# Splitting the last pair of layer 1 in three of four blocks, and layer 0's products in one instruction

### Which function is being tuned?

```python
def _cin_layer(h, x0, W, b):
    z = jnp.einsum('bhd,bmd->bhmd', h, x0).reshape(bsz, H * M, d)
    out = jnp.einsum('bcd,oc->bod', z, W) + b[None, :, None]
    return jax.nn.relu(out)
e = jnp.stack([tbl_0[ids[:, 0]], ..., tbl_31[ids[:, 31]]], axis=1)   # 1024 x 32 x 64
out0 = _cin_layer(e, e, W0, b0)                    # 128 rows; the first 64 go on
direct1 = _cin_layer(out0[:, :64, :], e, W1, b1)   # 128 rows
z = jnp.sum(jnp.concatenate([out0[:, 64:, :], direct1], axis=1), axis=-1)
h = jnp.concatenate([z, dense_ctx], axis=1)
h = jnp.maximum(h @ W_top1 + b_top1, 0.0)
h = jnp.maximum(h @ W_top2 + b_top2, 0.0)
y = h @ W_top3
```

### What was edited?

The last pair is handled by slot: slot 0 plain as before; slots 1 and 3 rounded by ScalarE, low part by VectorE, product in `full_ps`; slot 2 rounded by ScalarE, low part by GpSimd, product in `prod1`. The low part is multiplied in TensorE's next block. VectorE makes layer 0's products of a block in one instruction of 128 x 2048 in place of two of 128 x 1024. ScalarE's order at the end of a block changes: the rounding of pair 6 comes ahead of layer 0's activation, the copy of `base` ahead of the two others.

```diff
-             (1, 0, BYDVE), (1, 2, POOLED), (1, 4, POOLED), (1, 6, PLAIN)]
+             (1, 0, BYDVE), (1, 2, POOLED), (1, 4, POOLED), (1, 6, None)]
+    LAST = 7
+    LAST_KIND = [PLAIN, BYDVE, POOLED, BYDVE]
+        last_high = sb("last_high", [P, 2, N], fp32r)
+        last_low = sb("last_low", [P, 2, N], fp32r)
...
+            def low_last(t, s):                                    # GpSimd
+                wait_last(pool, last_rounded, t, s)
+                wait_last_before(pool, last_used, t, s, (POOLED, BYDVE))
+                nc.gpsimd.tensor_tensor(last_low[:, :, :], prod1[:, :, :], last_high[:, :, :].bitcast(fp32),
+                                        op=ALU.subtract).then_inc(last_split[s], 4)
...
+                    if LAST_KIND[c % 4] == POOLED:                 # after the five low parts of the block
+                        low_last(t, c % 4)
...
+            def round_last(t, s):                                  # ScalarE
+                wait_last(act, last_made, t, s)
+                wait_last_before(act, last_used, t, s, (POOLED, BYDVE))
+                src = full_ps if LAST_KIND[s] == BYDVE else prod1
+                nc.scalar.activation(last_high[:, :, :], src[:, :, :], ACT.Copy).then_inc(last_rounded[s], 4)
...
+                round_pair(t, 6)
                 if not (known(t) and t == T - 1):
                     relu0(t + 1)
-                round_pair(t, 6)
+                if LAST_KIND[s] != PLAIN:
+                    round_last(t, s)
+                if not (known(t) and t >= T - 2):
+                    copy_base(t + 2, par)
                 if par == 0 and not (known(t) and t == T - 2):
                     round_far(t + 2)
                 if not (known(t) and t == T - 1):
                     relu0_direct(t + 1, (s + 1) % 4)
-                if not (known(t) and t >= T - 2):
-                    copy_base(t + 2, par)
...
+            def all_products0(t, par):                             # VectorE
+                wait(dve, base_ready, t + 1)
+                for pair in range(2):
+                    wait_features(dve, part_of(2 * pair), t, par)
+                wait(dve, prod0_used, Z0 // 2 * t)
+                tile = base[:, :]
+                four_times = bass.AP(tile.tensor, tile.offset, [tile.ap[0], [0, Z0], [1, N]])
+                nc.vector.tensor_tensor(prod0[:, :, :, :].rearrange("p i a n -> p (i a) n"), four_times,
+                                        feat[:, par, 1:1 + Z0, :], op=ALU.mult).then_inc(prod0_ready, Z0 // 2)
...
+            def low_last(t, s):                                    # VectorE
+                wait_last(dve, last_rounded, t, s)
+                wait_last_before(dve, last_used, t, s, (POOLED, BYDVE))
+                nc.vector.tensor_tensor(last_low[:, :, :], full_ps[:, :, :], last_high[:, :, :].bitcast(fp32),
+                                        op=ALU.subtract).then_inc(last_split[s], 4)
...
-                product1(t, par, 0)
-                product1(t, par, 1)
-                if more:
-                    products0(t + 1, 1 - par, 0)
-                product1(t, par, 2)
-                if more:
-                    products0(t + 1, 1 - par, 1)
+                product1(t, s, 0)
+                if LAST_KIND[(s - 1) % 4] == BYDVE and not (known(t) and t == 0):
+                    low_last(t - 1, (s - 1) % 4)
+                product1(t, s, 1)
+                product1(t, s, 2)
+                if more:
+                    all_products0(t + 1, 1 - par)
                 low_part(t, 1)
...
+            def last_by_high(t, s):                                # TensorE
+                wait_last(pe, last_rounded, t, s)
+                for half in range(2):
+                    for weights in (w1_high, w1_low):
+                        nc.tensor.matmul(out1[s % 2][:, :], weights[:, NSP, half, :], last_high[:, half, :],
+                                         start=False, stop=False)
+            def last_by_low(t, s):
+                wait_last(pe, last_split, t, s)
+                for half in range(2):
+                    mm = nc.tensor.matmul(out1[s % 2][:, :], w1_high[:, NSP, half, :], last_low[:, half, :],
+                                          start=False, stop=half == 1)
+                mm.then_inc(last_used[s], 4)
...
                 if more:
                     layer0(t + 1, 0)
+                if LAST_KIND[(s - 1) % 4] != PLAIN and not (known(t) and t == 0):
+                    last_by_low(t - 1, (s - 1) % 4)
                 by_low(t, par, 0)
...
-                plain(t, par)
+                if LAST_KIND[s] == PLAIN:
+                    plain(t, s)
                 by_high(t, par, 6)
-                by_low(t, par, 6, last=True)
+                if LAST_KIND[s] != PLAIN:
+                    last_by_high(t, s)
+                by_low(t, par, 6, last=LAST_KIND[s] == PLAIN)
```

More of the change, by code:

```diff
@@ L41, in cin_tower_program @@
     PAIRS = [(0, 0, POOLED), (0, 2, BYDVE), (0, 4, POOLED), (0, 6, POOLED),
-             (1, 0, BYDVE), (1, 2, POOLED), (1, 4, POOLED), (1, 6, PLAIN)]
-    SPLIT = [i for i, p in enumerate(PAIRS) if p[2] != PLAIN]
+             (1, 0, BYDVE), (1, 2, POOLED), (1, 4, POOLED), (1, 6, None)]
+    LAST = 7
+    LAST_KIND = [PLAIN, BYDVE, POOLED, BYDVE]
+    SPLIT = [i for i, p in enumerate(PAIRS) if i != LAST]
     BY_POOL = [i for i, p in enumerate(PAIRS) if p[2] == POOLED]
@@ L46, in cin_tower_program @@
     NSP, NPOOL, NDVE = len(SPLIT), len(BY_POOL), len(BY_DVE)
-    PLAIN_K = [way * ZH + k for way, k, kind in PAIRS if kind == PLAIN][0]
+    NW = NSP + 1
     LOADS = [(0, 1), (1, 3), (3, 5), (5, 7), (7, RT)]
@@ L70, in cin_tower_program @@
         w1_plain_sb = sb("w1_plain_sb", [P, 2, P])
-        w1_high = sb("w1_high", [P, NSP, 2, P], fp32r)
-        w1_low = sb("w1_low", [P, NSP, 2, P], fp32r)
+        w1_high = sb("w1_high", [P, NW, 2, P], fp32r)
+        w1_low = sb("w1_low", [P, NW, 2, P], fp32r)
         b1_sb = sb("b1_sb", [P, 1])
@@ L152, in cin_tower_program @@
         hid1_ready = sem("hid1_ready")
-        prod1_ready = sem("prod1_ready")
-        prod1_used = sem("prod1_used")
+        last_made = [sem(f"last_made_{s}") for s in range(4)]
+        last_rounded = [sem(f"last_rounded_{s}") for s in range(4)]
+        last_split = [sem(f"last_split_{s}") for s in range(4)]
+        last_used = [sem(f"last_used_{s}") for s in range(4)]
         full_ready = sem("full_ready")
@@ L188, in wait_low, with wait_last, wait_product, wait_last_before @@
                 wait(eng, low_by_dve, NDVE * t + BY_DVE.index(i) + 1)
-        def wait_product(eng, t, i):
-            if PAIRS[i][2] == PLAIN:
-                wait(eng, prod1_ready, t + 1)
+        def wait_last(eng, semaphores, t, s):
+            wait(eng, semaphores[s], t - s + 4)
+        def wait_product(eng, t, i, s):
+            if i == LAST:
+                wait_last(eng, last_made, t, s)
             else:
                 wait_full(eng, t, i)
+        def wait_last_before(eng, semaphores, t, s, kinds):
+            back = [b for b in range(1, 5) if LAST_KIND[(s - b) % 4] in kinds][0]
+            if not (known(t) and t < back):
+                wait_last(eng, semaphores, t - back, (s - back) % 4)
         def wait_features(eng, part, t, par):
@@ L280, in step @@
                     move_far((s + 1) % 4)
-                wait_product(sp, t, 4)
+                wait_product(sp, t, 4, s)
                 load_features((s + 2) % 4, 1)
-                wait_product(sp, t, 5)
+                wait_product(sp, t, 5, s)
                 load_features((s + 2) % 4, 2)
-                wait_product(sp, t, 6)
+                wait_product(sp, t, 6, s)
                 load_features((s + 2) % 4, 3)
-                wait_product(sp, t, 7)
+                wait_product(sp, t, 7, s)
                 load_features((s + 2) % 4, 4)
@@ L411, in relu0 @@
                 wait(act, out0_ready, t + 1)
-                wait_product(act, t - 1, 3)
+                wait_full(act, t - 1, 3)
                 for q in (0, 2):
@@ L415, in relu0, with relu0_swapped @@
                 last.then_inc(hid0_ready, 1)
-            def relu0_swapped(t, q):
-                if q == 0:
-                    wait_product(act, t - 1, 7)
+            def relu0_swapped(t, s, q):
+                if q == 0 and not (known(t) and t == 0):
+                    wait_product(act, t - 1, LAST, (s - 1) % 4)
                 h = (q + 1) % 2
@@ L431, in relu1 @@
             def relu1(t, slot):
-                wait(act, split_used, NSP * (t + 1))
+                if LAST_KIND[slot] == PLAIN:
+                    wait(act, split_used, NSP * (t + 1))
+                else:
+                    wait_last(act, last_used, t, slot)
                 wait(act, summed1, t - 3)
@@ L445, in _ @@
             act.wait_ge(w1_loaded, 16)
-            for j, i in enumerate(SPLIT):
+            for j, i in enumerate(SPLIT + [LAST]):
                 way, k, _ = PAIRS[i]
@@ L453, in step @@
```

(62 more changed lines are left out.)

### What did one profiled run look like?

The page is one execution under the profiler, slowest core; times in us unless marked ns, Lnnn a source line. Parts: engine busy times, 40 slices in busy tenths (PEclk is TensorE's granted clock), DMA queues, the critical chain, the costliest instruction groups (busy, mean ns, idle before and its releaser), DMA issues.

```text
span 2007.4 us, 32142 instructions
## 1 busy us (share of the span) xinstructions
PE 1975.6 (98%) x7128; PEld 1347.1 (67%) x7128; DVE 1873.4 (93%) x1684; ACT 1563.0 (78%) x2146; POOL 1826.0 (91%) x1036
## 2 busy tenths in 40 slices
PE   4999999999999999999999999999999999999999
PEld 2666666666666666666666666666666666666665
DVE  4999999999999999999999999999999999999994
ACT  4777877877887787787787787788778778778775
POOL 4999999999999999999999999999999999999882
PEclk9999999999999999999999999999999999999999
DMA  8766666666666665665666666676666566666650
GB/s 224 187 168 186 187 170 180 186 175 177 188 178 171 188 184 167 188 186 165 188 187 168 181 190 172 177 188 177 172 188 182 168 189 185 164 187 186 168 146 1
DMA packets 277557, 352.15 MB, mean 175 GB/s; under 512 B 50927, under 2 KB 125039, under 8 KB 277394
## 3 DMA queue, kind: packets, MB, share of 16 engines
q1 hardware_dynamic: 232466, 326.62, 58.9%
q10 hardware_dynamic: 36864, 16.79, 3.0%
q0 software_dynamic: 8192, 8.40, 2.0%
HBM read 322.25 MB, written 16.78 MB: 169 GB/s over the span
## 4 chain that ended last, share of the span: by engine, by line
PE 97%; SPq 1%; POOL 1%; issue 1%; DMA 0%; ACT 0%; DVE 0%; ACTq 0%; POOLq 0%
PE out L642 22%; PE out L658 21%; PE out L660 21%; PE out L667 21%; PE out L674 11%; PE out L649 1%; SPq L230 1%; POOL emb L312 0%; DMA emb<-in_table_dram,rows_sb 0%; PE full_ps L745 0%; POOL low L307 0%; PE out L721 0%; PE out L725 0%; DMA firsts_sb<-in_firsts_dram 0%; DMA features_by_row<-emb 0%
## 5 line engine op out<-in xcount | busy, mean ns | idle before, releaser
L307 POOL TENSOR_TENSOR low<-full,high 128x1024 fp32r<-128x1024 f32 x640 | 1528.7, 2400 | 94.3 <-ACT high L401 86.5
L401 ACT ACTIVATE high<-full 128x1024 fp32r<-128x1024 f32 x640 | 672.2, 1050 | 204.4 <-DVE full L543 203.5
L543 DVE TENSOR_TENSOR full<-hid,feat 128x1024 f32<-128x1024 f32 x640 | 766.4, 1214 | 3.7 <-ACT hid L414 2.4
L658 PE MATMUL out<-high,w_high 128*128 128x512 f32 x1792 | 761.3, 425 | 3.7 <-ACT high L401 3.7
L660 PE MATMUL out<-high,w_low 128*128 128x512 f32 x1792 | 708.9, 396 | 0.0
L667 PE MATMUL out<-low,w_high 128*128 128x512 f32 x1792 | 611.5, 422 | 3.1 <-POOL low L307 3.1
L642 PE MATMUL out<-prod,w_sb 128*128 128x512 f32 x1024 | 487.0, 598 | 20.6 <-DVE prod L528 20.6
L667 PEld LDWEIGHTS out<-low,w_high 128*128 128x128 f32 x1792 | 338.7, 189 | 157.9 <-issue 76.1
L658 PEld LDWEIGHTS out<-high,w_high 128*128 128x128 f32 x1792 | 338.4, 189 | 108.4 <-issue 34.6
L660 PEld LDWEIGHTS out<-high,w_low 128*128 128x128 f32 x1792 | 338.2, 189 | 103.8 <-issue 30.6
L553 DVE TENSOR_TENSOR low<-full_ps,high 128x1024 fp32r<-128x1024 f32 x256 | 312.0, 1219 | 77.6 <-ACT high L401 77.6
(11 more groups left out here) (73 smaller groups left out, 652.5 us busy)
## 6 DMA issues: line engine op xcount, KB each, us to landing
feat<-features_by_row SPq DMA_DIRECT2D x2304, 128.0 KB, 3.4
features_by_row<-emb ACTq DMA_DIRECT2D x256, 64.0 KB
far_x<-features_by_row SPq DMA_DIRECT2D x128, 64.0 KB
far_stack<-far_high SPq DMA_DIRECT2D x128, 64.0 KB
far_stack<-far_low SPq DMA_DIRECT2D x64, 64.0 KB
emb<-in_table_dram,rows_sb POOLq DMA_INDIRECT x128, 3.5
emb<-in_table_dram,rows_now POOLq DMA_INDIRECT x128, 3.2
full<-in_w_dram SPq DMA_DIRECT2D x1, 1024.0 KB, 8.2
```

Of the source, the lines that this page charges most:

```text
L307: nc.gpsimd.tensor_tensor(low[:, j, :, :], full[:, BY_POOL.index(i), :, :], high[:, j, :, :].bitcast(fp32), op=ALU.subtract).then_inc(low_ ...
L401: nc.scalar.activation(high[:, j, :, :], src, ACT.Copy).then_inc(high_ready, 1)
L543: nc.vector.tensor_tensor(full[:, n, :, :], hidden, partners, op=ALU.mult).then_inc(full_ready, 1)
L658: nc.tensor.matmul(out1[par][:, :], w1_high[:, j, half, :], high[:, j, half, :], start=(i == 0 and half == 0), stop=False)
```

### What were the times without the change?

| | |
|---|---|
| time, median of 3 runs | 2010.11 us (2009.59 to 2013.47) |
| profiled execution: time, span | 2009.21 us, 2007.4 us |
| busy PE, DVE, POOL, ACT | 1975.6 (98%), 1873.4 (93%), 1826.0 (91%), 1563.0 us (78%) |
| granted TensorE clock | 1.00 throughout |
| chain that ended last | PE 97% |
| L307 low part by GpSimd, 640 times | mean 2400 ns |
| L553 low part by VectorE, 256 times | mean 1219 ns |
| L401 rounding by ScalarE, from `full` and `full_ps` | mean 1050 and 1011 ns |
| L528 layer 0's products, 256 times | mean 1213 ns |
| L312 gather, 256 times | mean 968 and 964 ns |

### What was expected?

GpSimd was to bound the kernel at about 15.19 us a block: 128 x 0.04 = +5 us, less about 1.5 us in the last six blocks and a little at the start, about +2 to +3: 2012 us, range 1998 to 2022.

### Faster or slower?

New time over old: 1.0072, so slower.

The change makes the kernel slower: 2026.25 us (median of 4 runs, 2026.02 to 2028.66) against 2009.85 us before in the same set of runs (4 runs, 2008.97 to 2013.47). The ratio of the comparison is 1.0072 with a 95% interval of 1.0059 to 1.0085; the two medians by themselves give 1.0082. The profiled execution has a span of 2026.8 us against 2007.4 us. It took 2028.66 us, 2.4 us more than the median of its kernel, so the spans lie further apart than the medians do.

A forecast was written before the change was run, and what follows sets the result against it.

The forecast's parts named there:

- TensorE saves 0.33 us for each split pair, 31 us if nothing else holds it: TensorE's last pair: a split pair takes 1.39 us against 1.72 plain, saving 0.33 us in 96 of 128 blocks.
- GpSimd goes from 14.60 to about 15.19 us a block and eats the gain: GpSimd's 32 more subtractions of 2.37 us, 76 us, exceed its about 70 us of waits; TensorE waits for its low parts.
- VectorE lands near 15.1 us and so stays behind GpSimd: VectorE per block: 0.60 us of waits, two more subtractions in four blocks cost 0.61, the merged product returns perhaps 0.06.
- ScalarE has room: ScalarE's order: the extra rounding goes into idle time ahead of layer 0's activation; no cost was given.
- The busiest engine sets the time: Whole block: GpSimd's 15.19 us is taken as the pace, while TensorE needs only 14.91.
- a way to 2022 us: Bursts of GpSimd and VectorE work in single blocks may cost both engines new waits, up to 2022 us.

### Why was the prediction wrong?

The forecast was 2012 us with a range to 2022; the kernel took 2026.25 us, 0.72% more than before (ratio 1.0072). The main cause of the measured outcome: VectorE, and not GpSimd, came to hold the block, with one wait for ScalarE that it cannot make up. VectorE's own order needs 15.154 us a block after the change (measured with the split of slot 2 taken back, where VectorE waited for nobody), already more than the 15.147 us at which TensorE paced the kernel before. In the block behind slot 2 it also waits for a rounding by ScalarE, which has one rounding more there: 17 times in 1000 us the instruction that waits starts 2.71 to 2.72 us behind the merged product instead of 2.20. That is once in four blocks, or 0.52 / 4 = 0.13 us a block. 15.154 + 0.13 = 15.284 us is the block that was measured, and 128 x (15.284 - 15.147) = 17.5 us is the loss, where the medians lie 16.4 us apart. GpSimd's load needs 15.18 to 15.20 us and stands just behind.

The runs bear this out. With the split of slot 2 taken back (no extra subtraction on GpSimd, no extra rounding on ScalarE there) the loss vanished (0.9994 of the time before). With VectorE's two subtractions taken away it fell to 1.0019. VectorE's order was then eased in the changed kernel: an unrelated instruction was put between a subtraction and the product that overwrites its place. VectorE's need and its wait together then come to some 15.154 - 0.21 + 0.13 = 15.07 us by these figures, GpSimd takes over, and the kernel took 1.0036 of the time before. With both at once, the split of slot 2 taken back and the order eased, it took 0.9900.

- **TensorE saves 0.33 us for each split pair, 31 us if nothing else holds it.** Right in kind, a little high in size: with two of four slots split and the other engines relieved, a block fell from 15.147 to 15.018 us, 0.13 where 2 x 0.33 / 4 = 0.16 was worked out. That is 0.26 us for each split pair.
- **GpSimd goes from 14.60 to about 15.19 us a block and eats the gain.** Its need is right: 15.18 to 15.20 us measured. With only slot 2 split this load held the kernel at 2015.8 us, 1.0019 of the time before. But in the changed kernel GpSimd does not set the pace. TensorE waits for its low parts (30.9 and 12.6 us in 1000), but neither VectorE nor ScalarE waits for GpSimd, and they wait for TensorE for 0.6 us in 1000. And 27 of the 30 groups of four blocks take 15.279 to 15.285 us a block, where the two kernels that GpSimd holds vary from 15.08 to 15.40. GpSimd's subtraction takes 2405 ns where VectorE's takes 1218. The Trainium skill, "GPSIMD Engine Reference", section "3.1 Elementwise — side-by-side cycle accounting", gives a ratio of 1.96 for a `tensor_tensor` add of 2048 fp32 elements a partition; this trace agrees, with 1.97 at 1024.
- **VectorE lands near 15.1 us and so stays behind GpSimd.** This is the step that failed, with the next one. It put VectorE at 15.10 us and the kernel had it at 15.284. The first part, 0.05 us, is in its own work. An extra subtraction takes 1.13 us of VectorE's time from start to start, not the 1.22 of its record. The free time was 0.72 us a block by the distances, not 0.60: 0.68 ahead of the low part (1.81 in place of 1.13), and 0.09 in every second block behind the sum of layer 0 (0.68 in place of 0.59). But each split by VectorE also puts two products right behind the low part whose place they overwrite, and these start 1.35 and 1.33 us behind it instead of 1.13. That is 0.21 us a block, and the forecast had no term for it. From 15.147 - 0.72 = 14.43, + 0.57 for the two subtractions, + 0.21, - 0.06 for the merged product gives 15.15; 15.154 was measured. Taking those waits away brought the ratio from 1.0072 to 1.0036, and from 0.9994 to 0.9900 with the split of slot 2 taken back. The Trainium skill, "VectorE: DVE Perf Modes", section "The DRAIN you can't avoid", tells of eight copies that took the same time with a semaphore raised behind each as with one behind the last alone. This trace agrees as far as raising goes: VectorE's instructions here each raise one and start 1.13 us apart. Waiting for the one of the instruction directly ahead is what shows 0.20 to 0.22 us.
- **ScalarE has room.** This step failed too, and is the other 0.13 us. It is true of ScalarE's sum (83% busy), not of the one place. The forecast let all of VectorE's 0.60 us of waits for ScalarE go; 0.13 us a block of distance stayed, all of it behind slot 2. Here is ScalarE's timeline after the change, from the block of slot 2 to the next:

```profile
994.00 1.06 ACT L426 ACTIVATE high<-full 128x1024 fp32r<-128x1024 f32 x1 [2.37 <-DVE full L600]
...
997.64 1.06 ACT L426 ACTIVATE high<-full 128x1024 fp32r<-128x1024 f32 x1
998.72 1.15 ACT L445 ACTIVATE hid<-out 64x512 f32<-64x512 f32 x2
999.79 1.05 ACT L432 ACTIVATE last_high<-prod 128x1024 fp32r<-128x1024 f32 x1
1000.87 0.60 ACT L419 ACTIVATE base<-feat 128x512 f32<-128x512 f32 x1
1001.41 0.30 ACT L439 ACTIVATE far_high<-far 128x128 fp32r<-128x128 f32 x1
...
1005.65 1.01 ACT L426 ACTIVATE high<-full_ps 128x1024 fp32r<-128x1024 f32 x1
```

The timeline of VectorE has these, of which the second waits for the last of those lines:

```profile
1003.97 2.28 DVE L576 TENSOR_TENSOR prod<-base,feat 128x2048 f32<-128x2048 f32 x1
1006.68 1.22 DVE L612 TENSOR_TENSOR low<-full_ps,high 128x1024 fp32r<-128x1024 f32 x1 [0.43 <-ACT high L426]
```

And this is ScalarE's timeline at the same place in the kernel with the split of slot 2 taken back, where VectorE waits for nothing:

```profile
989.25 1.06 ACT L426 ACTIVATE high<-full 128x1024 fp32r<-128x1024 f32 x1 [0.15 <-DMA feat<-features_by_row]
990.34 1.15 ACT L445 ACTIVATE hid<-out 64x512 f32<-64x512 f32 x2
991.51 0.60 ACT L419 ACTIVATE base<-feat 128x512 f32<-128x512 f32 x1
...
996.29 1.01 ACT L426 ACTIVATE high<-full_ps 128x1024 fp32r<-128x1024 f32 x1
```

From 994.00, where ScalarE last waited for VectorE, to 1006.66 no wait of it over 0.15 us is listed: it works off its order, and what it started with came from VectorE, not from GpSimd. The forecast saw the extra rounding go into idle time ahead of layer 0's activation; it stands behind that activation (`hid`, 998.72), and from there on nothing is idle. From the rounding of pair 6 to that of pair 1 takes 1005.65 - 997.64 = 8.01 us with the extra rounding and 996.29 - 989.25 = 7.04 without. Behind slots 1 and 3 ScalarE has an extra rounding too, but there VectorE has an extra subtraction and two late products as well and does not arrive first. An engine with no free time cannot make such a wait up. GpSimd waits near there too, for the line of 1001.41 (10 times in 1000 us, 4.2 us in all), but it has 0.08 to 0.10 us a block to spare.
- **The busiest engine sets the time.** The forecast took GpSimd's 15.19 us and named new waits only as a way to 2022 us. The rule itself held: the block is that of the slowest engine, once the wait that comes round every four blocks is counted to it. What was wrong is which engine that is.
- **The start.** Some 109 us into the span the changed kernel was already 4.2 us late, by the same sum of layer 1 in both traces. With all slots plain it was 0.2 us late there; in the profiled execution of every kernel with a split slot it was 3 us or more. The forecast had nothing for it. But executions of one kernel differ by more (the kernel before took 2009.43 to 2016.08 us in 26 runs), and the longer blocks alone give 17.5 us, where the medians lie 16.4 us apart. So it is not shown that the change costs anything at the start. TensorE's granted clock from 20 to 50 us was 1.00 in the trace before and 0.72 after; with all slots plain it was 0.72 too.

What is left open: no run took GpSimd's extra subtraction away and left ScalarE's rounding in place, or the reverse. That the wait for ScalarE makes the 0.13 us, and GpSimd's load none of it, is read from the traces, where the sum comes out to within 0.01 us.

### What carries over to other kernels?

Before work is moved off the engine that sets the pace, set it against the free time of each engine that takes it, from start-to-start distances. An engine that comes out filled cannot make up any wait, so look for the stretch of the loop in which it waits for a third engine, even one whose average shows room (ScalarE was 83% busy), and add that wait to its need before the engines are compared. Look also at what the new instruction does to its neighbours on its own engine: a buffer that is read by one instruction and overwritten by the next costs a wait of its own (0.20 to 0.22 us here), and with an unrelated instruction between them starts were back at 1.13 us. Where several engines stand within half a per cent of each other, relieving one of them only shows the next: here moving less (two slots instead of three) and reordering two instructions turned +0.7% into -1.0%, where reordering alone left +0.4%.

### What did the runs show of the hardware?

A product on VectorE that waits for the subtraction directly ahead of it starts 1.31 to 1.36 us behind it; with another instruction between, starts are 1.13 us apart (128 x 1024 fp32). One instruction of 128 x 2048 takes 2.20 us to the next start, two of 128 x 1024 take 2.26. GpSimd's subtraction took 2400 ns with VectorE 93% busy (before) and 2405 and 2412 ns with VectorE 96% busy (after).
